# Weighted sums and value scalings in pairs of key groups, sixteen exponential slots, projections staged in lin2's tiles, and ffn2's high parts cast on ScalarE

**Profile.** How to read it: one execution, slowest core, us unless ns; L and a number is a source line. 1 busy time by engine, 2 the same in 40 slices (tenths; PEclk the granted TensorE clock), 3 DMA queues, 4 the chain that set the end, 5 groups by cost and what they waited for, 6 DMA issues and landing times. The chain is left out here.

```text
span 3474.2 us, 66665 instructions
## 1 busy us (share of the span) xinstructions
PE 3209.4 (92%) x19200; PEld 2260.1 (65%) x19200; DVE 2682.8 (77%) x5811; ACT 2219.6 (64%) x5184; POOL 1638.7 (47%) x2094
## 2 busy tenths in 40 slices
PE   5799999999999999999999999999999999999997
PEld 2566667666667666667666677666676666676656
DVE  5578787778777788877788877787877787777872
ACT  3556766667766667766667666667666677666672
POOL 4344454444454444545444544444544444544443
PEclk9899999999999999999999999999999999999998
DMA  5333322333322333222333223333223333223300
GB/s 161 85 92 86 91 70 58 91 91 85 91 58 67 88 90 85 82 58 79 91 85 91 74 59 85 91 85 91 68 60 91 91 85 89 56 72 86 86 19 19
DMA packets 170655, 276.30 MB, mean 80 GB/s; under 512 B 13668, under 2 KB 62952, under 8 KB 169960
## 3 DMA queue, kind: packets, MB, share of 16 engines
q1 hardware_dynamic: 170472, 274.61, 29.5%
HBM read 173.89 MB, written 100.66 MB: 79 GB/s over the span
## 5 line engine op out<-in xcount | busy, mean ns | idle before, releaser
L766 DVE TENSOR_REDUCE negmax<-score 128x1 f32<-128x512 f32 x2048 | 1328.7, 680 | 392.6 <-PE score L438 388.0
L643 ACT ACTIVATE E<-score,negmax 128x512 f32<-128x512 f32 x2048 | 1391.0, 687 | 285.1 <-DVE negmax L766 179.7
L438 PE MATMUL score<-qst,kst 128*128 128x512 f32 x2048 | 841.6, 445 | 69.4 <-ACT E L643 58.6
L438 PEld LDWEIGHTS score<-qst,kst 128*128 128x128 f32 x2048 | 374.8, 188 | 576.9 <-ACT E L643 417.3
L949 POOL TENSOR_SCALAR veps<-mv 128x2 f32<-128x2 f32 (+1 forms) x224 | 67.6, 302 | 1244.7 <-DVE mv L733 1238.8
L450 PE MATMUL pv<-E,vpad 128*32 128x512 f32 x4096 | 552.8, 612 | 54.4 <-DVE vpad L782 50.5
L417 PE MATMUL bl<-F,hs 128*128 128x256 f32 x3072 | 413.3, 282 | 48.6 <-DVE hs L863 48.6
L417 PE MATMUL bl<-W,hs 128*128 128x256 f32 x3072 | 442.0, 281 | 2.7 <-POOL hs L1003 2.6
L417 PEld LDWEIGHTS bl<-W,hs 128*128 128x128 f32 x3072 | 423.1, 188 | 29.6 <-POOL hs L1003 5.0
L417 PEld LDWEIGHTS bl<-F,hs 128*128 128x128 f32 x3072 | 388.6, 188 | 79.8 <-DVE hs L863 68.8
L643 ACT ACTIVATION_READ_ACCUMULATOR E<-score,negmax 128x1 f32 x2048 | 409.4, 200 | 0.0
(11 more groups left out here) (106 smaller groups left out, 4114.6 us busy)
## 6 DMA issues: line engine op xcount, KB each, us to landing
qst<-q_scratch SPq DMA_DIRECT2D x256, 256.0 KB, 5.2
kst<-k_scratch SPq DMA_DIRECT2D x256, 256.0 KB, 4.1
k_scratch<-qkhl SPq DMA_DIRECT2D x192, 256.0 KB
q_scratch<-qkhl SPq DMA_DIRECT2D x128, 256.0 KB
xa<-in_x SPq DMA_DIRECT2D x32, 512.0 KB, 3.4
x<-in_x SPq DMA_DIRECT2D x32, 512.0 KB, 3.3
out<-x SPq DMA_DIRECT2D x64, 256.0 KB, 2.2
E<-in_f SPq DMA_DIRECT2D x2, 1024.0 KB, 9.0
```

Source lines behind the costliest of these rows:

```text
L438: pe.matmul(SB[j][:], kst[:, par, j, sc * P:(sc + 1) * P], qst[:, 4 * half + j, :], start=True, stop=True).then_inc(s_score, 1)
L643: act.activation(E[:, t % ES, :], SB[t % 4][:], ACT.Exp, bias=negmax[:, t:t + 1], accum_out=Z[:, t // 4, t % 4:t % 4 + 1]).then_inc(s_exp, 1)
L766: dve.tensor_reduce(negmax[:, t:t + 1], SB[t % 4][:], AX.X, ALU.max, negate=True).then_inc(s_max, 1)
```

**Old kernel.**

| what | value |
|---|---|
| time, median of 3 runs | 3476.16 us (3475.63 to 3479.26) |
| the profiled execution | 3475.99 us, span 3474.2 us |
| TensorE busy | 3209.4 us (92%) |
| VectorE busy | 2682.8 us (77%) |
| ScalarE busy | 2219.6 us (64%) |
| GpSimd busy | 1638.7 us (47%) |
| score maxima, VectorE (2048) | 1328.7 us |
| exponentials, ScalarE (2048) | 1391.0 us |
| reciprocals of Z, VectorE (512) | 84.0 us, 164 ns each |

**Task.**

```python
# layer 1, on layernorm(x)
q, k, v = projections(src)                      # 16 heads of 16
scores = einsum("bthd,bshd->bhts", q, k) / sqrt(16)
attention = softmax(scores, axis=-2)            # over t, the queries
post = gelu(einsum("bhts,bshd->bthd", attention, v)) / sqrt(S)
x = layer_norm(src + post.reshape(B, S, d) @ out_w.T + out_b, ln1_g, ln1_b)
ff = gelu(x @ lin1_w.T + lin1_b) @ lin2_w.T + lin2_b
x_out = x_in + layer_norm(x + ff, ln2_g, ln2_b)
# layer 2, on layernorm(x)
expert_out = gelu_tanh(xt @ w1 + b1) @ w2 + b2  # w1: 256x1024, w2: 1024x256
out = x_out + expert_out * sum(top-2 router probabilities, renormalised)
```

**Modification.**

- Weighted sums: one call of `add_pv` for a pair of groups, eight matmuls in a row, placed behind the third score tile of every second group; `invert_z` and `scale_v` work on a pair (128x8 sums, 128x128 values) once in eight tiles. The table PLACES has a fourth position in each group and is laid out anew.
- E has 16 slots, so an exponential waits for the weighted sum of two pairs before.
- The staged q and k projections (high and low parts) lie in g, the tile of lin1's and ffn1's outputs, and no longer in a tile of their own. ScalarE waits until they are written to DRAM before ffn1's first gelu overwrites them, and until lin2's last split has read g before the first projection overwrites it.
- ffn2's high parts are cast by ScalarE, between its gelus, and no longer by VectorE.
- GpSimd's norm subtracts the mean; the operation that negated it is gone. Late weights go through other tiles at the start.

```diff
-    ES = 8
+    ES = 16
+    NP = G // 2
...
-        qkhl = sb("qkhl", [P, 2, 2, 2, S], F32R)
...
-        vpad = sb("vpad", [P, 2, 2, 4, 2 * HD])
+        vpad = sb("vpad", [P, 2, 2, 2, 4, 2 * HD])
...
+        def qkhl(half, is_k, part):
+            return g[:, 4 * half + 2 * is_k + part, :].bitcast(F32R)
...
         PLACES = {(gr, at): w for gr, at, *w in (
-            (0, 0, "F", 3), (0, 1, "F", 4), (1, 1, "A", 0), (1, 2, "F", 5), (2, 0, "F", 6), (2, 2, "F", 7),
-            (3, 0, "F", 8), (3, 1, "F", 9), (3, 2, "A", 1), (4, 0, "F", 10), (4, 2, "F", 11),
-            (5, 0, "F", 12), (5, 2, "F", 13), (6, 0, "F", 14), (6, 2, "F", 15), (7, 0, "Q", 0),
-            (7, 2, "Q", 1), (8, 1, "Q", 2), (9, 0, "Q", 3), (10, 0, "Q", 4), (10, 2, "Q", 5),
-            (11, 1, "V", 0), (11, 2, "Q", 6), (12, 0, "Q", 7), (13, 0, "N", 0), (13, 1, "V", 1),
-            (13, 2, "V", 2), (14, 0, "N", 1), (14, 2, "V", 3), (15, 0, "R", 0), (15, 1, "R", 1),
-            (15, 2, "R", 2), (16, 0, "R", 3))}
+            (0, 0, "F", 3), (0, 3, "F", 4), (0, 1, "F", 5), (1, 0, "F", 6), (1, 3, "A", 0), (1, 1, "F", 7),
+            (2, 2, "F", 8), (3, 0, "F", 9), (3, 3, "A", 1), (3, 1, "F", 10), (4, 2, "F", 11),
+            (5, 0, "F", 12), (5, 3, "F", 13), (5, 1, "F", 14), (6, 2, "F", 15), (7, 0, "Q", 0),
+            (7, 1, "Q", 1), (8, 2, "Q", 2), (9, 0, "Q", 3), (9, 1, "V", 0), (10, 2, "Q", 4),
+            (11, 0, "Q", 5), (11, 1, "V", 1), (12, 0, "Q", 6), (12, 2, "Q", 7), (13, 0, "N", 0),
+            (13, 2, "V", 2), (14, 0, "N", 1), (14, 2, "V", 3), (15, 0, "R", 0), (15, 3, "R", 1),
+            (15, 1, "R", 2), (15, 2, "R", 3))}
...
-                def add_pv(gr):
-                    half, sc, par, _ = head_of(gr, 0)
-                    pe.wait_ge(s_vpad, G * i + gr + 1)
...
+                def add_pv(pair):
+                    pe.wait_ge(s_vpad, NP * i + pair + 1)
...
+                    for gr in (2 * pair, 2 * pair + 1):
+                        half, sc, par, _ = head_of(gr, 0)
+                        for j in range(4):
+                            mm = pe.matmul(PV[32 * j:32 * j + 32, :], vpad[:, pair % 2, gr % 2, par, j, :],
+                                           E[:, (4 * gr + j) % ES, :], start=(gr % 8 == 0), stop=(gr % 8 == 7))
                     mm.then_inc(s_pv, 1)
...
-                        if j == 1 and cur and gr >= 1:
-                            add_pv(gr - 1)
-                        at = (0, None, 1, 2)[j]
+                        if j == 2 and cur and 2 <= gr <= G and gr % 2 == 0:
+                            add_pv(gr // 2 - 1)
+                        at = (0, 3, 1, 2)[j]
...
-                    elif t % 4 == 0:
-                        act.wait_ge(s_pv, G * i + t // 4 - 1)
+                    if t >= ES and t % 8 == 0:
+                        act.wait_ge(s_pv, NP * i + t // 8 - 1)
...
+                def ffn2_hi(k):
+                    if k < 2:
+                        act.wait_ge(s_f2, 8 * m + 7 + k)
+                    else:
+                        act.wait_ge(s_n2, 8 * m + k - 1)
+                    carrier(act)
+                    act.wait_ge(s_n1g, 8 * m + k + 1)
+                    act.activation(hs[:, k % 2, 0, :], g[:, k, :], ACT.Copy).then_inc(s_n2hi, 1)
+
+                if nxt:
+                    projections_kept()
                 if prv:
...
+                    for k in range(3):
+                        gelu_tanh(k)
+                    ffn2_hi(0)
+                    ffn2_hi(1)
+                    gelu_tanh(3)
+                    for k in range(2, FT):
+                        ffn2_hi(k)
+                        if k + 2 < FT:
+                            gelu_tanh(k + 2)
...
-                def invert_z(gr):
-                    dve.wait_ge(s_exp, T * i + 4 * gr + 4)
-                    dve.reciprocal(rZ[:, gr % 2, :], Z[:, gr, :]).then_inc(s_rz, 1)
...
+                def invert_z(pair):
+                    dve.wait_ge(s_exp, T * i + 8 * pair + 8)
+                    dve.reciprocal(rZ[:, pair % 2, :, :], Z[:, 2 * pair:2 * pair + 2, :]).then_inc(s_rz, 1)
...
-                    if cur and t % 4 == 3 and 7 <= t < T + 4:
-                        invert_z(t // 4 - 1)
-                        scale_v(t // 4 - 1)
+                    if cur and t % 8 == 3 and 11 <= t < T + 4:
+                        invert_z(t // 8 - 1)
+                        scale_v(t // 8 - 1)
...
-                    dve.tensor_copy(hs[:, k % 2, 0, :], g[:, k, :]).then_inc(s_n2hi, 1)
```

More of the change, by code:

```diff
@@ L90, in build @@
         Z = sb("Z", [P, G, 4])
-        rZ = sb("rZ", [P, 2, 4])
+        rZ = sb("rZ", [P, 2, 2, 4])
         stats = sb("stats", [P, 4, CH, 6])
@@ L94, in build @@
         veps = sb("veps", [P, 4, CH])
-        negmean = sb("negmean", [P, 4, CH])
         rstd = sb("rstd", [P, 4, CH])
@@ L119, in build @@
         s_w = sem("weights_loaded")
-        s_wl = [sem(f"late_weights_loaded{n}") for n in range(4)]
+        s_wl = [sem(f"late_weights_loaded{n}") for n in range(5)]
         s_lhi = sem("late_weights_hi")
@@ L202, in build @@
         late = [
[L203 to L206, removed]
+            (flat(E)[:, 2 * W_COLS:3 * W_COLS], W1, w1, slice(0, KT)),
+            (flat(E)[:, 0:W_COLS], F1, f1, slice(0, KT)),
+            (flat(E)[:, W_COLS:2 * W_COLS], F2, f2, slice(0, FT)),
+            (flat(y1), W2, w2, slice(0, FT // 2)),
+            (flat(x1), W2, w2, slice(FT // 2, FT)),
         ]
@@ L235, in place_behind @@
         def place_behind(t, lag):
-            for at in range(3):
-                gr, rest = divmod(t - lag - (2, 4, 5)[at], 4)
+            for at in (0, 3, 1, 2):
+                gr, rest = divmod(t - lag - (2, 4, 5, 3)[at], 4)
                 if rest == 0 and (gr, at) in PLACES:
@@ L284, in _ @@
             sp.dma_start(gains[:], gb.unsqueeze(0).to_broadcast([P, 6, D])).then_inc(s_w, 16)
-            for n in (1, 2, 3, 0):
-                raw, _w, src = late[n]
-                sp.dma_start(raw, src.rearrange("p a b -> p (a b)")).then_inc(s_wl[n], 16)
+            for n in (1, 2, 0, 3, 4):
+                raw, _w, src, at = late[n]
+                if n == 3:
+                    sp.wait_ge(s_wlo, NW)
+                sp.dma_start(raw, src[:, at, :].rearrange("p a b -> p (a b)")).then_inc(s_wl[n], 16)
             def body(i):
@@ L313, in keep_q @@
                         sp.dma_start(q_scr[half, :, HD * part:HD * (part + 1), :],
-                                     qkhl[:, half, 0, part, :].bitcast(F32)).then_inc(s_qscr[half], 16)
+                                     qkhl(half, 0, part).bitcast(F32)).then_inc(s_qscr[half], 16)
                 def keep_k(half):
@@ L324, in keep_k @@
                         sp.dma_start(k_scr[half, :, HD * n:HD * (n + 1), :],
-                                     qkhl[:, half, 1, n % 2, :].bitcast(F32)).then_inc(s_kscr[half], 16)
+                                     qkhl(half, 1, n % 2).bitcast(F32)).then_inc(s_kscr[half], 16)
                 def load_q(half):
@@ L439, in scores @@
                               start=True, stop=True).then_inc(s_score, 1)
-                def add_pv(gr):
-                    half, sc, par, _ = head_of(gr, 0)
-                    pe.wait_ge(s_vpad, G * i + gr + 1)
-                    if gr == 0:
+                def add_pv(pair):
+                    pe.wait_ge(s_vpad, NP * i + pair + 1)
+                    if pair == 0:
                         reached(pe, s_pg, 2 * i)
                         reached(pe, s_n1g, 8 * (i - 1))
-                    if gr == 8:
+                    if pair == 4:
                         pe.wait_ge(s_praw, i + 1)
-                    for j in range(4):
-                        mm = pe.matmul(PV[32 * j:32 * j + 32, :], vpad[:, gr % 2, par, j, :], E[:, (4 * gr + j) % ES, :],
-                                       start=(gr % 8 == 0), stop=(gr % 8 == 7))
+                    for gr in (2 * pair, 2 * pair + 1):
[3 more added lines that the diff above has]
+                                           E[:, (4 * gr + j) % ES, :], start=(gr % 8 == 0), stop=(gr % 8 == 7))
                     mm.then_inc(s_pv, 1)
@@ L519, in body @@
                 if isinstance(i, int) and i == 1:
-                    pe.wait_ge(s_llo, 3)
+                    pe.wait_ge(s_llo, 4)
                 other("F", 0)
@@ L620, in evacuate @@
                         act.wait_ge(s_qk, 4 * (i + 1) + job + 1)
+                        if job == 0 and prv:
+                            act.wait_ge(s_f2lo, 8 * (m + 1))
+                            carrier(act)
                         if job % 2 == 0:
@@ L626, in evacuate @@
                         tile = (0, 2, 1, 3)[job]
-                        act.activation(qkhl[:, job // 2, job % 2, 0, :], QL[:], ACT.Identity,
+                        act.activation(qkhl(job // 2, job % 2, 0), QL[:], ACT.Identity,
                                        bias=bqk_c[:, tile:tile + 1]).then_inc(s_qkhi, 1)
@@ L634, in exp @@
```

(78 more changed lines are left out.)

5 lines of the change are left out of this document (removed).

**Effect.** The edit cost 2.5% of the run time.

The changed kernel takes 3562.41 us (median of 4 runs, 3545.68 to 3579.69) against 3475.89 us before (4 runs, 3474.17 to 3479.26): a ratio of 1.0248, with a 95% interval of 1.0197 to 1.0299. It is slower by 2.5%, clear of the spread of the runs, though the interval's lower end lies just under 2%; 3403 us was forecast. The profiled execution took 3545.68 us, its span is 3543.9 us, at a mean granted clock of 0.978 (before 0.986). The four runs spread more than those of before, and the slower ones have the lower clock: 0.978, 0.974, 0.972 and 0.969 at 3545.68, 3557.82, 3567.01 and 3579.69 us.

What follows compares the result with a forecast made beforehand. VectorE was taken to set the pace for about 30 us of a turn. Terms 2.0 + 0.5 + 0.3 - 0.5 gave 2.3 us a turn, 73 us over 32 turns: 3403 us, between 3345 and 3470.

Steps and rivals of the forecast that it cites:

- The doubled burst: In attention, eight weighted-sum matmuls take about 2.1 us with no score made; charged 0.5 us a turn.
- the way to the other side: In attention, the burst starves four score banks, stalling exponentials 0.9 us a pair; near 3530 us; slower given chance 0.15.
- the eight dropped small GpSimd operations are worth nothing: On GpSimd, dropping eight small operations was credited with no gain.
- The paired scalings: In attention, half the reciprocals and scalings free 4 us of VectorE a turn, about half where it limits: 2 us.
- the slots: In attention, sixteen slots remove the exponentials' wait for weighted sums, overlapping the VectorE limit; counted 0.5 us a turn.
- The casts: High casts leaving VectorE are 5 us a turn, but TensorE limits that stage; counted 0.3 us a turn.
- the chain cast, low part, matmul stays as long: Where high casts leave VectorE, this chain keeps its length, so the casts count only 0.3 us a turn.
- Staging in lin2's tiles at no cost: Staging projections there costs nothing: lin2's splits end 9 us before the first projection is evacuated.

**Why the prediction was wrong.**

The main cause of the slower time is in the attention: the burst of eight weighted-sum matmuls in a row, once for two groups, together with the table of places laid out around it. With the sums one group at a time and the old places, all else as changed, the kernel takes 3364.27 us instead of 3562.41. The second cause is GpSimd's norm, slowed by writing it as subtract, multiply: with that alone put back the changed kernel takes 3472.08 us. With both undone it takes 3315.34 us, so the rest of the change gains 160 us. In one order of steps: 3476 before, less 160 for casts, paired scalings, sixteen slots and staging; plus 35 for the new places, 122 for the burst, 90 for the norm; 3563. With the burst put in first it is 82 for the burst and 75 for the places.

**The doubled burst, charged 0.5 us a turn.** This is the step that failed most. In the new table the burst costs 122 us, 3.9 us in each of 31 turns. The prediction compared the burst's own length, about 2.1 us (measured 1.92), with the exponentials in hand, and left out that the sums share their stretch of TensorE's order with the projections' and lin2's pieces. In the turn looked at, burst, two scores and two projection pieces make 4.4 us between a score and the end of the work that ScalarE wants next; ScalarE has four exponentials for that time and stands 0.94 us behind them; only four score banks let it work ahead. The attention stages together grew by 118 us. It also had no term for the clock: with the burst the granted clock falls to 0.50 in the middle of many attentions (16 of them with the old norm put back); there the attention takes 66.5 us instead of 64.9, and with the sums spread no full turn shows it. In one such turn the burst took 3.26 us and ScalarE stood 2.55 us. By estimate that is 26 of the 122 us; what decides in which turns the clock falls is open. Splitting the burst around one score made it worse (3519.42 us against 3472.08, both with the old norm), so its length without a score is not the whole of it. The prediction named a burst that starves the score banks as the way to the other side, at 0.9 us a pair and 3530 us in all, and gave it too little weight.

**The new table of places, charged nothing.** It costs 35 us with single sums and 75 us under the burst. The prediction has no term for it. Which of its pieces costs was not run.

**The norm, "the eight dropped small GpSimd operations are worth nothing".** The dropped operations (seven a turn in the trace, 71 us of GpSimd in all) were looked at and the one that replaced them was not. In the kernel before the norm's pair add, multiply took 555 to 689 ns on 128x256; in the changed kernel subtract, multiply takes 1227 to 1284 ns. With the mean copied to a tile of its own it still took 1284 ns, so it is the pair of operations and not where the mean lies. Near the end of a turn the first layer norm now ends last: TensorE waited 75.6 us for its rows in 32 times, in the turn looked at 2.1 us, and the granted clock then read 0.70 and 0.50 over the next 4 us. Where it falls, in 10 of 30 turns, the stretch to the next attention takes 14.8 us instead of 13.3. What it costs depends on what else is late: 90 us in the changed kernel, 49 us with the sums spread; in the kernel before, the slow norm alone made it 53 us faster: the attention stages got shorter by 47.7 us and the value scalings by 48.1 us, but that the second caused the first was not shown.

The Trainium skill, GPSIMD Engine Reference, section Engine selection, calls one-input operations on GpSimd "roughly line-rate". The traces come near that for add, multiply (555 ns for 256 elements a partition, beside 413 ns for VectorE's statistics over as many) and disagree for subtract, multiply, at 1227 ns; here the measurement decides.

**The paired scalings and the slots, forecast 2.0 + 0.5 us a turn.** That these parts gain was right. One doubled scaling and one doubled reciprocal together measured 345 + 189 = 534 ns a pair, against an estimate of 0.6 to 0.7 us. With the casts already moved, the rest of the change without burst, places and slow norm took the kernel from 3413.95 to 3315.34 us and the attention from 63.86 to 60.70 us, 3.2 us a turn against 2.5 forecast. The exponentials' wait for the weighted sums, 98.5 us in the whole run before and credited with 0.5 us a turn, is gone too. How the 3.2 us divide among scalings, slots, staging and sums one group later was not run, so which of the two terms was mis-sized stays open. In the changed kernel it cannot be seen, as the waits for scores and exponentials eat it: VectorE is busy 282 us less (2682.8 to 2401.0) and waits 179 us more for scores.

**The casts, forecast at 0.3 us a turn.** The term was mis-sized. Moved alone they took the kernel before to 3413.95 us and shortened the stage of ffn1 and ffn2 by 2.05 us a turn. The prediction had read the waits: 5.3 us of the matmuls and 7.4 us of the weight loads in three turns, which is 1.8 to 2.5 us a turn. It set this down to 0.3 us because "the chain cast, low part, matmul stays as long". That step failed: with the casts on ScalarE the matmuls' wait for the two parts of ffn2's input fell from 48.6 to 3.0 us over the run. The Trainium skill, Perfetto Trace Analysis, section Identifying the Most-Contended Engine, says that matmul busy time is a poor measure of how near TensorE is to its limit. The traces agree: TensorE was busy for 93% of these stages before (732 of 785 us), and moving the casts still made them 7% shorter.

**Staging in lin2's tiles at no cost.** Nothing measured speaks against it, but it wasn't run alone.

**What to carry to other kernels.**

Where one engine's program feeds two others in a fixed order, add up what stands between two feeds, all kinds of work together, and hold it against what the consumer has in hand; merging small pieces saves overhead (here 20 us of TensorE, 541.3 to 521.0 in the new table) and can lose six times that (122 us) in stalls. Read a replaced operation as carefully as a removed one: the same arithmetic with another pair of operations doubled an instruction's time. And put the parts of such a change to the clock one by one, since here three parts hid what the others gain, 160 us.

**What the hardware showed that was not expected.**

- GpSimd's two-step scalar operation on 128x256 float32 takes 555 to 689 ns as add, multiply and 1223 to 1298 ns as subtract, multiply, whether the mean lies beside the variance or in a tile of its own.
- At a granted clock of 1.00 eight matmuls on 32 columns each, in a row, take TensorE 1.92 us; twice four take 2.13 us (1.065 us each).
- Behind the 2.1 us wait for the first layer norm the granted clock fell to the lower level (0.70 and 0.50 in two windows of 2 us, 0.95 in the next). It comes there in 10 of 30 turns, which are then about 1.5 us longer; in the attention, with the burst, it comes in 11 to 27 of 31 turns, by kernel, which are then 1.2 to 1.6 us longer (in 4 where the burst is split). In the one looked at, TensorE had waited 0.28, 0.66, 0.17 and 0.17 us for score banks just before the burst in which the clock fell. And the changed kernel's four runs differ by 34 us with mean clocks from 0.978 to 0.969, where the kernel before spreads by 5 us.
- A slower instruction on GpSimd made a kernel faster by 53 us (3476.43 to 3423.42), with VectorE's scalings going from 415 to 321 ns in the mean. The link between the two was not tested.
